# A token tower on one core: norms of all batches in one product, relu attention in row halves, and the first two head groups side by side

### What is the reference?

```
# 1. token graph (per batch b)
rel[j,i]  = (x[j] == x[i]) and j >= i and x[j] != 0 and x[i] != 0
A         = rel / max(rel.sum(over j), 1)
pos_index = (length - position) * (x != 0)        # length: count of x != 0
pe        = emb_table[pos_index]                  # 128 x 64
pe        = pe / max(sqrt(sum over tokens of pe*pe), 1e-12)   # one norm per batch and feature
h         = A^T @ (pe @ W_in^T) + b_oah
# 2. relu attention on xn = layernorm(h)
logits = (xn Wq^T)(xn Wk^T)^T, zero above the diagonal
h      = h + relu(logits) / max(row, 1) @ (xn Wv^T) @ Wo^T
# 3. head attention (4 heads, 4 experts of queries, softmax), gates, feed forward
h      = h + ffn(layernorm(h))
```

### Which lines change?

In the token graph the per-group squares, norm products and powers are gone. Each batch's used rows of the table are one run of rows, shifted by the batch's length; that pattern (`placed`) is made at the start for all batches at once: GpSimd splits the shift into eight bits, VectorE applies a conditional shift per bit, TensorE turns the pattern and multiplies it with the squared table, and ScalarE takes the power -1/2 of all norms by Ln and Exp. In the relu attention GpSimd normalises; the logits are products over 64 rows instead of over a block diagonal; the context has 64 columns per batch instead of 128; one VectorE operation stores a group. In the head attention the preparation of group 1 runs beside that of group 0, in banks 6 and 7.

```diff
 # token_graph
+                sp.dma_start(rows2[:], ins["table"].rearrange("(c j) h -> j c h", c=2)).then_inc(S["table"], 16)
...
-                def roots(it, g, u, s):
-                    pool.wait_ge(S["inv0"], g + 1)
-                    pool.tensor_tensor(inv[:, s, 2:4], inv[:, s, 0:2], cst[:, C_NHALF:C_NHALF + 1].to_broadcast([128, 2]), ALU.pow).then_inc(S["inv"], 1)
-                rounds_out(NG // 2, [(1, roots)])
+                pool.wait_ge(S["count"], 2)
+                for k in range(7, -1, -1):
+                    d = cnt[:, 1:2] if k == 7 else bit[:, 2, k + 1:k + 2]
+                    if k < 7:
+                        pool.wait_ge(S["rest"], 7 - k)
+                    for j, op in enumerate((ALU.is_ge, ALU.is_lt)):
+                        pool.tensor_scalar(bit[:, j, k:k + 1], d, float(1 << k), None, op).then_inc(S["bit"], 1)
+                    if k:
+                        pool.wait_ge(S["bit"], 2 * (8 - k))
+                        pool.tensor_scalar(bit[:, 3, k:k + 1], bit[:, 0, k:k + 1], -float(1 << k), None, ALU.mult).then_inc(S["taken"], 1)
+                        pool.wait_ge(S["taken"], 8 - k)
+                        pool.tensor_tensor(bit[:, 2, k:k + 1], bit[:, 3, k:k + 1], d, ALU.add).then_inc(S["rest"], 1)
...
+                dve.tensor_tensor(rows2[:], rows2[:], rows2[:], ALU.mult).then_inc(S["rows2"], 1)
+                dve.wait_ge(S["clear"], 2)
+                for i in range(8):
+                    k = 7 - i
+                    x, y, n = placed[:, i % 2], placed[:, 1 - i % 2], 1 << k
+                    dve.wait_ge(S["bit"], 2 * (i + 1))
+                    if i:
+                        dve.wait_ge(S["placed"], i)
+                    dve.tensor_scalar(y, x, bit[:, 1, k:k + 1], None, ALU.mult).then_inc(S["half"], 1)
+                    dve.wait_ge(S["half"], i + 1)
+                    dve.scalar_tensor_tensor(y[:, n:2 * T], x[:, 0:2 * T - n], bit[:, 0, k:k + 1], y[:, n:2 * T], ALU.mult, ALU.add).then_inc(S["placed"], 1)
+                dve.wait_ge(S["ps_placed"], 1)
+                dve.tensor_copy(placed_t[:].rearrange("p c b -> p (c b)"), ps[2][:, 0:2 * B]).then_inc(S["placed_t"], 1)
+                dve.wait_ge(S["ps_sums"], 1)
+                dve.tensor_scalar(inv[:], ps[3][:, 0:B // 2], 1e-24, None, ALU.max).then_inc(S["sums"], 1)
...
-                    for q in range(GB):
-                        ins_ = dve.scalar_tensor_tensor(
-                            sq[:, s, q, :], pe_rows[:, s, q, 0:H], seen_t[:, bass.ds(g * GB + q, 1)],
-                            pe_rows[:, s, q, 0:H], ALU.mult, ALU.mult)
-                    ins_.then_inc(S["sq"], 1)
...
+                def inverse():
+                    act.wait_ge(S["sums"], 1)
+                    act.activation(inv[:], inv[:], ACT.Ln).then_inc(S["logs"], 1)
+                    act.wait_ge(S["logs"], 1)
+                    act.activation(inv[:], inv[:], ACT.Exp, scale=-0.5).then_inc(S["inv"], 1)
...
+                pe.wait_ge(S["placed"], 8)
+                for c in range(2):
+                    m = pe.transpose(ps[2][:, c * B:(c + 1) * B], placed[:, 0, c * T:(c + 1) * T], ident)
...
+                    pe.matmul(ps[3][r, 0:B // 2], sq0[0:1, r], pairs[:, k, :], start=True, stop=False)
+                    pe.matmul(ps[3][r, 0:B // 2], rows2[:, 0, :], used[:, 0, k, :], start=False, stop=False)
+                    m = pe.matmul(ps[3][r, 0:B // 2], rows2[:, 1, :], used[:, 1, k, :], start=False, stop=True)
+                m.then_inc(S["ps_sums"], 1)
                 W.products_a(pe)
...
-                    for p in range(2):
-                        m = pe.matmul(ps[2 + u][:, p:p + 1], sq[:, s, 2 * p:2 * p + 2, :].rearrange("p b c -> p (b c)"),
-                                      cst[:, C_ONE:C_ONE + 1], start=True, stop=True)
-                    m.then_inc(S["ps_nrm"], 1)
 # LayerNorm, new
+    def apply_by_groups(self, pool, out, x, g, steps):
+        c = slice(g * GB, (g + 1) * GB)
+        pool.wait_ge(self.S["rstd"], g * GB // self.CHUNK + 1)
+        def each(t):
+            return t[:, c].rearrange("p (b o) -> p b o", o=1).to_broadcast([T, GB, H])
+        pool.tensor_tensor(out, x[:, c, :], each(self.mean), ALU.subtract).then_inc(steps, 1)
+        pool.wait_ge(steps, g + 1)
+        return pool.tensor_tensor(out, out, each(self.rstd), ALU.mult)
 # relu_attention
-                pool.memset(ubd[:], 0.0).then_inc(S["zeroed"], 1)
...
+                    ln.apply_by_groups(pool, xn[:, u], H_all, g, S["apart"]).then_inc(S["xn"], 1)
...
-                    ln.apply(dve, xn[:, u], H_all, g).then_inc(S["xn"], 1)
...
-                    dve.wait_ge(S["ps_l"], g + 1)
+                    dve.wait_ge(S["ps_l"], g - u + 2)
...
-                    for q in range(GB):
-                        o = (q % 2) * H
-                        i = dve.scalar_tensor_tensor(H_all[:, bass.ds(g * GB + q, 1), :], c[:, q:q + 1, o:o + H],
-                                                     cst[:, C_RC:C_RC + 1], H_all[:, bass.ds(g * GB + q, 1), :],
-                                                     ALU.mult, ALU.add)
+                    dve.scalar_tensor_tensor(h, ps[6 + u][:, 0:GB * H], cst[:, C_RC:C_RC + 1], h, ALU.mult, ALU.add).then_inc(S["h"], 1)
...
-                    for k in range(2):
-                        r = slice(k * H, (k + 1) * H)
-                        i = act.activation(ubd[r, s, :, k * T:(k + 1) * T],
-                                           ps[2 + u][r, 0:2 * T].rearrange("p (a b) -> p a b", a=2), ACT.Copy)
-                    i.then_inc(S["u"], 1)
+                    act.activation(qt[:, s].rearrange("p a b -> p (a b)"), ps[2 + u][:, 0:2 * T], ACT.Copy).then_inc(S["u"], 1)
...
-                    at_least(pe, S["att"], g - 1)
+                    at_least(pe, S["att"], g - u)
                     for p in range(2):
-                        m = pe.matmul(ps[4 + u][:, p * 2 * T:(p + 1) * 2 * T], xt[:, s, p, :], ubd[:, s, p, :], start=True, stop=True)
+                        for k in range(2):
+                            r = slice(k * H, (k + 1) * H)
+                            m = pe.matmul(ps[4 + k][:, (2 * u + p) * T:(2 * u + p + 1) * T], xt[r, s, p, :], qt[r, s, p, :], start=True, stop=True)
...
-                        m = pe.matmul(ps[6 + u][:, q * 128:(q + 1) * 128], att[:, u, q, :], val[:, s, q // 2, :], start=True, stop=True)
+                        m = pe.matmul(ps[6 + u][:, q * H:(q + 1) * H], att[:, u, 2 * (q % 2) + q // 2, :], val[:, s, q // 2, (q % 2) * H:(q % 2 + 1) * H], start=True, stop=True)
 # head_attention, TensorE's start (turned, keys, query of ScalarE likewise with bank 0 or 6)
                 turn(0, 0)
+                turn(1, 1, 6)
                 keys(0, 0)
                 values(0, 0)
+                keys(1, 1, 6)
                 pe.wait_ge(S["k"], 1)
                 query(0, 0, 0)
+                pe.wait_ge(S["k"], 2)
+                query(0, 0, 1, 6)
+                pe.wait_ge(S["v"], 1)
+                values(1, 1)
                 pe.wait_ge(S["q"], 1)
-                query(0, 0, 1)
+                query(1, 1, 0)
                 pe.wait_ge(S["q"], 2)
-                turn(1, 1)
-                pe.wait_ge(S["v"], 1)
-                keys(1, 1)
-                values(1, 1)
-                pe.wait_ge(S["k"], 2)
-                query(1, 1, 0)
-                pe.wait_ge(S["q"], 3)
-                query(1, 1, 1)
+                query(1, 1, 1, 6)
```

More of the change, by code:

```diff
@@ L139, in token_graph @@
         key_t = sb("a_key_t", [T, B])
-        seen_t = sb("a_seen_t", [T, B])
+        placed = sb("a_placed", [B, 2, 2 * T])
+        bit = sb("a_bit", [B, 4, 8])
+        placed_t = sb("a_placed_t", [T, 2, B])
+        rows2 = sb("a_rows2", [T, 2, H])
         emb0 = sb("a_emb0", [1, H])
         sq0 = sb("a_sq0", [1, 2 * H])
-        base = sb("a_base", [128, B // 2])
+        inv = sb("a_inv", [128, B // 2])
         w_in = sb("a_w_in", [128, 128])
@@ L148, in token_graph @@
         rel = sb("a_rel", [T, 4, GB, T])
-        sq = sb("a_sq", [T, 4, GB, H])
         rn = sb("a_rn", [T, 2, GB, 2])
         agg = sb("a_agg", [T, 2, GB, H])
-        inv = sb("a_inv", [128, 4, 4])
         xt = sb("a_xt", [128, 2, 2, T])
-        S = signals(nc, ctx, "a", "ids consts weights zeroed ones idf seen count row row_i id_t off_t key_t seen_t "
-                    "sq0 base ps_count ps_id ps_base pe_in0 pe_in1 pe_in2 pe_in3 row_in0 row_in1 row_in2 row_in3 rel sq ps_agg ps_nrm rn rn1 agg inv0 inv1 inv "
+        S = signals(nc, ctx, "a", "ids consts weights zeroed ones idf seen count row row_i id_t off_t key_t "
+                    "sq0 table rows2 clear bit taken rest half placed ps_placed placed_t ps_sums sums logs ps_count ps_id pe_in0 pe_in1 pe_in2 pe_in3 row_in0 row_in1 row_in2 row_in3 rel ps_agg rn rn1 agg inv "
                     "ps_xt xt ps_h h stats")
@@ L212, in _ @@
```

(86 more changed lines are left out.)

18 lines of the change are left out of this document (1 added, 17 removed).

### What did one profiled run look like?

The page is one execution under the profiler, slowest core; times in us unless marked ns, Lnnn a source line. Parts: engine busy times, 40 slices in busy tenths (PEclk is TensorE's granted clock), DMA queues, the critical chain, the costliest instruction groups (busy, mean ns, idle before and its releaser), DMA issues.

```text
span 1065.8 us, 25338 instructions
## 1 busy us (share of the span) xinstructions
PE 980.7 (92%) x8958; PEld 641.9 (60%) x8958; DVE 840.3 (79%) x2654; ACT 519.9 (49%) x946; POOL 261.0 (24%) x340
## 2 busy tenths in 40 slices
PE   4898979995799999999999999999999999968885
PEld 4898869994355555555555555555555555425554
DVE  3899989996377888888888888888888887736875
ACT  0111134452255655655665555565555656536663
POOL 0121210002004223322422332232232233242443
PEclk9956669996599999999999999999999999979998
DMA  3333300000000000000000000000000000000112
GB/s 105 111 97 102 106 4 2 1 2 10 11 19 17 14 14 22 13 14 22 14 13 14 22 14 13 23 13 13 16 20 13 14 22 14 3 1 21 40 49 52
DMA packets 52583, 29.02 MB, mean 27 GB/s; under 512 B 41682, under 2 KB 44130, under 8 KB 52466
## 3 DMA queue, kind: packets, MB, share of 16 engines
q1 hardware_dynamic: 39922, 20.76, 7.8%
q10 hardware_dynamic: 12544, 6.71, 2.3%
HBM read 13.80 MB, written 4.19 MB: 17 GB/s over the span
## 4 chain that ended last, share of the span: by engine, by line
PE 67%; DVE 3%; issue 2%; POOL 2%; ACT 1%; SPq 0%; DMA 0%; POOLq 0%; ACTq 0%
PE bank L1022 13%; PE bank L1034 12%; PE bank L1041 10%; PE bank L1010 9%; PE bank L996 7%; PE bank L1026 3%; PE bank L1011 3%; PE bank L978 2%; POOL c_qk L1206 2%; PE bank L986 2%; PE bank L1340 2%; PE bank L1354 1%; PE bank L1333 1%; DVE c_qk L1226 1%; PE bank L971 1%
## 5 line engine op out<-in xcount | busy, mean ns | idle before, releaser
L920 ACT ACTIVATE c_p<-bank 128x1024 f32<-128x1024 f32 x256 | 248.2, 1021 | 251.8 <-PE bank L1026 251.8
L774 DVE TENSOR_REDUCE c_nmax<-bank 128x4 f32<-128x512 f32 (+3 forms) x512 | 226.5, 485 | 61.5 <-PE bank L1011 59.5
L714 POOL TENSOR_TENSOR c_oz<-c_oz,c_gs 128x256 f32<-128x256 f32 x128 | 78.2, 642 | 496.7 <-DVE c_gs L816 496.7
L1022 PE MATMUL bank<-c_qk 32*128 32x512 f32 x1024 | 146.9, 643 | 0.4 <-DMA c_qk<-c_nmax_t 0.4
L1010 PE MATMUL bank<-c_kbd,c_qk 128*128 128x512 bf16 (+3 forms) x512 | 140.5, 315 | 1.2 <-DVE c_nmax L774 0.6
L1034 PE MATMUL bank<-c_p,c_v 128*32 128x512 f32 x1024 | 136.4, 604 | 4.0 <-ACT c_p L920 3.9
L1041 PE MATMUL bank<-w_sel,c_om 128*128 128x84 f32 x1024 | 137.4, 277 | 0.8 <-DVE c_om L783 0.8
L1041 PEld LDWEIGHTS bank<-w_sel,c_om 128*128 128x128 f32 x1024 | 124.1, 191 | 18.1 <-DVE c_om L783 1.7
L1022 PEld LDWEIGHTS bank<-c_qk 32*128 32x128 f32 x1024 | 40.2, 183 | 107.2 <-ACT c_qk L906 50.3
L783 DVE TENSOR_TENSOR c_om<-bank,c_live 128x512 f32<-128x512 f32 x128 | 88.2, 689 | 18.5 <-PE bank L1034 12.1
L906 ACT ACTIVATE c_qk<-bank,w_b_q 128x512 f32<-128x512 f32 x128 | 80.9, 683 | 36.2 <-PE bank L996 36.2
(11 more groups left out here) (176 smaller groups left out, 1574.2 us busy)
## 6 DMA issues: line engine op xcount, KB each, us to landing
c_kbd<-c_qk SPq DMA_DIRECT2D x128, 64.0 KB, 2.0
a_id_rows<-in_x SPq DMA_DIRECT2D x16, 256.0 KB, 3.3
a_id_rows<-in_x ACTq DMA_DIRECT2D x16, 256.0 KB, 3.4
c_qk<-c_nmax_t SPq DMA_DIRECT2D x256, 4.0 KB
out_h<-c_qk SPq DMA_DIRECT2D x16, 256.0 KB, 2.6
a_pe_rows<-in_table SPq DMA_DIRECT2D x64, 32.0 KB, 2.4
a_pe_rows<-in_table ACTq DMA_DIRECT2D x64, 32.0 KB, 2.2
cst<-in_consts SPq DMA_DIRECT2D x1, 642.0 KB, 4.3
```

What stands on the lines that cost most here:

```text
L774: i = dve.tensor_reduce(nmax[:, u, b // 2, :, b % 2, a], MB[(3 * b + j) % 2][:, at:at + NH * w] .rearrange("p (n w) -> p n w", n=NH), X, A ...
L920: act.activation(P[:, b % 2, 2 * h:2 * h + 2, :].rearrange("p n c -> p (n c)"), banks[:, 2 * h * 512:(2 * h + 2) * 512], ACT.Exp).then_inc ...
L1022: pe.matmul(ps[n], K[r, q, b, :], Q[r, q, b, :], start=True, stop=False, skip_group_check=True)
```

### How fast was the old version?

| what | value |
|---|---|
| time, median of 3 (lowest to highest) | 1068.56 us (1066.96 to 1070.91) |
| the profiled execution: its time; its span | 1067.72 us; 1065.8 us |
| granted TensorE clock, mean | 0.931 |
| busy share of the span | PE 92%, PEld 60%, DVE 79%, ACT 49%, POOL 24% |
| chain that ended last, by engine | PE 67%, DVE 3%, issue 2%, POOL 2%, ACT 1% |
| first group of the token graph on DVE | at 22.60 us |
| last wait of TensorE before the first weights' products | at 11.30 us, on a weight transfer |
| normalising of the head attention's first group on DVE | from 252.17 us |
| GpSimd, TENSOR_TENSOR 128x256 f32 (L714) | 642 ns each |

### Faster or slower?

New time over old: 0.969, so faster.

The changed kernel takes 1037.3 us (median, 1035.35 to 1038.16) beside 1069.7 us (1066.96 to 1073.26) of the kernel before; the ratio is 0.969, with a 95% interval of 0.966 to 0.973. The span of the profiled execution falls from 1065.8 to 1033.5 us, by 32.3 us.

What follows compares the result with a forecast made beforehand. It took TensorE and VectorE, both nearly full, to bound the token graph and relu attention. Token graph 25, start -5, relu attention 15 and head setup 5 sum to 40 us, 1068.6 to about 1028 us; range 1010 to 1045, 8 in 10.

Steps and rivals of the forecast that it cites:

- Token graph, forecast 25 us off: Token graph: VectorE loses the squares (27.7 us) and TensorE the norm products (26.2 us); 25 us booked as gain.
- a cut counts only as far as both engines get it: Token graph and relu attention: TensorE and VectorE are each nearly full, so the smaller cut sets the gain.
- What was said of the pace afterwards: Token graph: after the cuts, TensorE's remaining weight loads set the pace at the low clock; 25 us booked.
- its widest term: Token graph: TensorE's clock, granted at half speed; if it rises, VectorE paces and more is won; no size given.
- The start, forecast 5 us lost: Start: serial chain of eight steps of two VectorE operations, estimated 8 us, about 3 hidden behind weights' transfers; 5 us lost.
- Relu attention, forecast 15 us off: Relu attention: VectorE gives up normalising, TensorE's logits halve, TensorE then paces; 15 us gained.
- The logits in row halves: Relu attention: TensorE's logits, 30.5 us, should halve as two row halves run side by side.
- The context product: Relu attention: it sheds columns but no weight loads, so it was given no gain.
- The second step: Relu attention: VectorE gives up 30.3 us of normalising to GpSimd, as one side of the 15 us gain.
- Head setup, forecast 5 us off: Head setup: ScalarE's four query copies wait 5.1 us for query products between them; two banks let these alternate; 5 us gained.
- The forecast's way of ending slower: Relu attention: GpSimd's two passes per group stretched 4.3 times, to 5.5 us; stage about 176, kernel about 1120 us; slower 0.03.

### Why was the prediction right in its direction and off in its terms?

The kernel became 32 us faster (1069.7 to 1037.3 us) where 40 us were forecast, and the time lies in the range of 1010 to 1045 us. The main cause of the gain is the token graph's loop, 128.1 to 104.5 us, where the norms of all batches in one product relieve two engines, TensorE and VectorE, that were both near their limit (9.92 and 9.76 of 10 us busy between 70 and 80 us). The three other terms were mis-sized, and the errors partly cancel, so that the total came as close as it did is partly luck.

1. **Token graph, forecast 25 us off, measured 23.6.** The step was that a cut counts only as far as both engines get it. The runs bear it out in the main: with VectorE's squares put back the loop took 127.5 us, so TensorE's cut alone gives 0.6 us; with TensorE's products put back it took 118.8 us, so VectorE's cut alone gives about 9.3 us (that kernel varied by 10 us between executions); both together give 23.6. Taken strictly the step was too strong, since VectorE's cut alone was still worth something. What was said of the pace afterwards was wrong: not TensorE at the half clock sets it but ScalarE, whose queue issues five transfers and copies in 6.25 us per pair of groups on average. With three of these five transfers taken out (one of the same bytes instead of four) the loop fell by another 7.2 us to 97.3 us, and VectorE (9.72 of 10 us busy) was next. With that queue relieved the loop is thus 30.8 us shorter than before, and that the forecast of 25 came so near to 23.6 is partly luck. TensorE's clock, which the forecast called its widest term, hardly moved: granted between 70 and 120 us were 0.64 before and 0.67 after, on average. The trace before could have told of the queue: in the 128 us loop ScalarE was all but idle by its busy time, since issuing is not counted as busy, yet four row transfers took 3.5 to 4.1 us of its queue in each pair.

2. **The start, forecast 5 us lost, measured 9.8.** The chain was counted as sixteen VectorE operations of 0.28 us, and 3 us were taken as hidden behind the weights' transfers. VectorE's operations took 0.34 to 0.48 us, and in the later part GpSimd's splitting of the shift into bits set the pace, about 1.5 us per bit: two comparisons, a product and a sum, each waiting for what came before. From the first shift, at 7.86 us, to the weights' products that wait behind it, at 21.13, the chain took 13.3 us where 8 were estimated. Nothing was hidden, because TensorE's list has the weights' products behind the pattern; they began 9.83 us later. With the products put first, and the work the same, the loop started at 23.0 instead of 32.4 us and the kernel took 1027.7 us. So 9.4 us of the loss are order, not work.

3. **Relu attention, forecast 15 us off, measured 8.0.** Two steps failed. The logits in row halves did not take half: in a pair of groups they went from 1.73 us (181.66 to 183.39 us in the timeline of the kernel before) to 1.09 us (181.95 to 183.04 after), and the pair's rhythm from 5.71 to 5.17 us, which over 16 pairs is 8.6 us. There are sixteen weight loads of 64x128 where there were eight of 128x128, and the loads are no shorter for having half the rows: 187 against 190 ns each. The Trainium skill, "TensorE: Matmul & The Clock Gate", section "LDWEIGHTS (loading the stationary operand)", says that a load's time goes by its columns, not its rows; the trace agrees (187 against 190 ns). That the loads are what kept the logits from half is argued from this and not tested by a run. The context product, whose loads stayed as they were (192 ns each), kept its time with half the columns: 31.3 to 30.4 us busy, as forecast.
   The second step was that GpSimd's normalising was one of the two sides of the gain. With the normalising put back on VectorE the stage took 92.7 us, no longer than with GpSimd's (93.5 us). Only with the store also back in four operations it took 99.4 us, with VectorE full. So VectorE could not keep both; losing the four stores for a single one (15.2 us busy instead of 26.1 us) was enough. Whether the move to GpSimd alone would have been enough no run shows.

4. **Head setup, forecast 5 us off, measured 9.3.** ScalarE's copies between the query products left the chain as forecast. The chain before had three of them, 1.27 us each, 3.8 us. What was left out: the query products on it shrank too, from 8.2 us (1.91, 2.10, 2.10, 2.08) to 4.9 us (2.81 for two of the four, 0.96, 1.13). Those before ran at a granted clock of 0.50, which held from 252 to 287 us. In the changed kernel TensorE is busy without gaps from 240.0 to 246.7 us, the clock of that stretch reads 0.74, and 1.00 behind it (the first window is the kernel before, the others the changed one):

```profile
268.00:277.00 9.00, 6.68 (x30) 4.36 (x30) 0.49 (x2) 2.64 (x5) 0.00 (x0) 0.50 0.12 31
```

```profile
240.00:246.70 6.70, 6.68 (x48) 5.86 (x47) 2.51 (x12) 4.15 (x7) 0.00 (x0) 0.74 0.33 81
246.70:255.60 8.90, 4.76 (x36) 2.20 (x34) 7.23 (x19) 1.66 (x4) 0.00 (x0) 1.00 0.01 2
```

   Copies and query products make 7.1 of the 9.3 us; the rest is not split up. All of this is read from the two traces; how much of it is the clock and how much the order was not separated by a run. Only the clock behind the query products is ruled out: the setup took 24.9 to 25.3 us in all seven kernels that have the new order, though the granted clock of its last 5.2 us lay anywhere from 0.50 to 1.00 in them.

5. **The forecast's way of ending slower** was that GpSimd's two passes per group of the relu attention's normalising would be stretched 4.3 times by VectorE. They were not: 613 to 617 ns for the first of the two passes, beside a VectorE that was 62 to 74% busy between 150 and 210 us.

The errors partly cancel: 4.8 us too little loss at the start, 1.4 us too much gain in the token graph and 7.0 in the relu attention, less 4.3 us too little gain in the setup and 1.2 in the rest, make the 7.7 us between the forecast of 40 us and the 32.3 us by which the span fell.

### What carries over to other kernels?

When two engines are full, price each one's cut alone and ask for a third queue that comes next; an engine that issues transfers can pace a loop while its busy time is low, so read its queue's start-to-start rhythm, not its busy share. Work that is taken out of a loop and put at the start costs its whole chain unless the lists of the engines let other work pass it: here moving the products of the weights ahead of it was worth 9.4 us. A move of work to an idle engine is worth nothing where another cut already gave the busy engine room, so undo such parts one by one before they are kept.

### What did the runs show that had not been expected?

- GpSimd's tiny operations (128x1) depend on what VectorE does: one took 0.37 us while VectorE shifted a pattern in SBUF and 0.22 us where VectorE evicted from PSUM in its place, and the step of four operations 1.57 and 1.17 us. The pairing is not clean: another of them took 0.45 us beside the shifts, but 0.19 us where it began within 0.01 us of one. The Trainium skill, "SBUF — State Buffer", section "SBUF: two separate sides", says that GpSimd and a VectorE operation in a two-port mode or with two SBUF inputs share a pair of ports as an exclusive lock, so that one of them waits for the other's whole instruction; the direction agrees here (0.37 against 0.22 us), and these runs do not show which operand holds the lock.
- The other way round VectorE is slowed beside GpSimd, rarely: in the relu attention VectorE's one operation per 32 batches that subtracts two statistics in SBUF took 633 ns in three of four cases beside GpSimd's passes and 206 ns when GpSimd was done; with the normalising on VectorE all four took 205 to 212 ns. VectorE's large operations there, which read PSUM, kept their time (686 against 685 ns for the masked logits).
- The granted clock reads 1.00 in the first 50 to 60 us, but TensorE does not work there as it does later at 1.00: with the norm products put back on TensorE it is full with 48 instructions between 50 and 60 us at a granted 1.00, with 73 in the next window at 1.00, and with 49 between 100 and 110 us at 0.50. The value of the first windows is better checked against the rate of a full TensorE.
